# Queries and keys as pairs of 16-bit parts in an attention layer with a gated output

## The chip, the core and the metric

One NeuronCore of a Trainium2 chip runs the whole program. Its engines work side by side and meet at semaphores only: TensorE (PE) multiplies matrices into PSUM banks, ScalarE (ACT) applies functions, VectorE (DVE) and GpSimd (POOL) do elementwise work and reductions, and SyncE (SP) issues the DMAs. The metric is the device time of one execution in microseconds (us).

## The reference

The input x is 4 x 1024 x 128. It is normalised along its last axis, goes through causal attention with 16 heads of 64, and the projected result is multiplied by a gate and added to x:

```
xn = layernorm(x)
q, k, v = xn @ Wq + bq, xn @ Wk + bk, xn @ Wv + bv      # 16 heads of 64
att = softmax(mask(q @ k.T / 8)) / 8
s = concat_heads(att @ v) @ proj
g = silu(xn @ quantize_int4(kernel) + bias + (xn @ a) @ b)
out = x + s * g
```

## The kernel before

The work is cut into 32 units: a unit is one batch and one pair of heads (u // 8 is the batch, u % 8 the pair). Five programs, one for each engine, run through the same units. The order of each is written out: the tables AT, V_AT and ONCE give every step a time, `program` sorts them, and each engine works its list strictly in that order, waiting at semaphores. A step of unit u stands at 20 u plus its table entry. The times only make the order; nothing on the chip waits for them.

Precision is kept by splitting: a number is a high part plus a low part, and a product is three matmuls (or two, with the parts stacked along the contraction). For queries and keys the parts are four-byte "fp32r" tiles. For each unit:

- **qk.** PE makes four PSUM banks, Q and K in two halves of 512 tokens, both heads in one bank (rows 0 to 63 are one head, 64 to 127 the other; three matmuls each, L792 to L794). ACT takes the high part out, one head at a time, with the bias added (L537). DVE takes the low part out, also head by head (L705). K's low part goes straight to rows 64 to 127 of KA, Q's to QB. SP copies Q's high part to the lower half of QA (L391) and K's high part to KB (L395), 512 KB each for both heads. So KA holds K high over K low, QA holds Q high twice, and KB and QB hold K high and Q low with one more row.
- **max.** For the maximum of each score row PE makes the causal scores from QA and KA alone (L875, 24 matmuls of 128 to 512 columns), and DVE reduces them out of the bank (L623, L626). The 128 x 8 maxima of a head are transposed on PE (maxT, L898), negated by DVE (neg_max, L747) and put as one row under QB by a DMA (L407); KB has ones in that row, so that the score matmul subtracts the maximum.
- **score.** 20 pieces of 128 keys by up to 512 queries (PIECES), each a pair of matmuls, KA with QA (L819) and KB with QB (L820), into two alternating banks. ACT exponentiates a bank into one of four slots (L508, with the scale 1/8 as an immediate number), POOL clears what lies above the diagonal in eight of the pieces (L493), ACT makes the 16-bit high part (L519, "split") and POOL the low part (L449).
- **pv.** PE multiplies the parts by V's parts, 240 matmuls of 65 columns or less (L850), into two banks; DVE divides (L638, L643).
- **the rest.** z is transposed (L904), copied by ACT (L551) and projected (L910); the gate takes three matmuls and short steps on DVE, POOL and ACT; the output row goes out.

The "turn" banks, four of PSUM's eight, are shared by qk, max, V, transposes, projection and gate; `deal_banks` gives a matmul the bank that its reader frees first. V is made once for four units. At the start of a batch DVE takes the statistics of x (L654) and POOL normalises it (L474); weights of pair 2 and up are loaded, transposed and split during the first units.

Of the kernel before, what the change touches and what calls it, by code (L numbers as in the profile page):

```python
# [36 lines left out]
for _i in range(4, T):  # L37
# [5 lines left out]
TINY = 1.0e-34  # L43
GAIN = 32.0
# [10 lines left out]


# [3 lines left out]
        "score": (-0.66, 0.51, 1.36, 1.97, 2.61, 3.99, 4.69, 4.84, 7.28, 7.96, 10.88, 11.43, 12.4, 13.53, 14.41,  # L60
            15.03, 15.38, 16.5, 17.39, 18),
        "pv": (5.61, 6.33, 7.35, 8.86, 9.57, 11.52, 12.34, 12.76, 13, 14.57, 15.33, 15.94, 17.01, 18.94, 18.94,
            21.39, 21.47, 21.47, 22.91, 22.91),
        "max": (-9.99, -9.84, -8.71, -8.49, -7.37, -6.65, -6.65, -6.11, -5.47, -5.2, -5.02, -4.7, -3.66, -2.13,
            -1.77, -1.25, 0.54, 1.26, 1.9, 2.05, 3.29, 4, 4.68, 4.81),
        "maxT": (-3.27, 7.71),
        "qk": (-20.55, -16.97, -15.34, -10.49),
        "zT": (18.27, 26.88),
        "proj": (28.99,),
        "gate": (21.66,),  # L70
    },
    "act": {
        "score": (-0.72, 3.48, 3.48, 3.62, 4.6, 5.52, 6.36, 6.47, 7.85, 8.2, 9.72, 11.88, 11.88, 12.95, 14.83, 15.03,
            15.32, 16, 17.84, 18.66),
        "split": (3.55, 3.8, 4.14, 4.31, 5.42, 6.62, 8, 8.22, 8.46, 12.07, 12.2, 12.68, 12.68, 13.73, 15.03, 15.71,
            17.44, 17.99, 19.23, 20.95),
        "qk": (-20.19, -14.38, -12.75, -11.68),
        "zT_copy": (18.41, 26.73),
        "g_exp": (24.69,),
    },  # L80
    "dve": {
        "max": (-12.05, -11.95, -11.16, -11.01, -8.93, -8.53, -8.53, -8.41, -8.11, -7.58, -7.58, -7.13, -4.97, -2.87,
            -2.03, -1.79, 0.14, 0.91, 1.23, 1.77, 2.99, 3.58, 3.75, 3.93),
        "qk_lo": (-18.96, -15.86, -13.58, -11.12),
        "z": (4.56, 12.91, 15.5, 22.57),
        "neg_max": (-5.05, 5.24),
        "g_y": (22.1,),
        "out": (27.41,),
        "g_div": (24.74,),
    },  # L90
    "pool": {
        "score": (-1.22, -0.65, -0.21, -0.03, 0.19, 4.86, 6.9, 7.4, 7.97, 10.01, 11.48, 11.78, 11.78, 11.99, 11.99,
            12.01, 15.55, 15.74, 16.5, 17.56),
        "split": (0.61, 1.51, 1.51, 3.09, 6.48, 6.93, 8.73, 10.2, 11.01, 12, 12.57, 13.83, 13.83, 13.83, 15, 16.1,
            16.62, 16.62, 18.68, 19.13),
        "g_low": (21.33,),
        "g_den": (24.13,),
        "g_silu": (27.55,),
        "out": (30.94,),
    },  # L100
    "sp": {
        "qk": (-47.55, -47.39, -37.63, -36.66),
        "neg_max": (-31.33, -26.3),
        "out": (24.49,),
# [5 lines left out]
        "v": (4.89, 11.45),  # L110
    },
    "act": {
        "v1": (6.61, 9.81),
    },
    "dve": {
        "v2": (4.55, 10),
# [79 lines left out]
def attention_kernel(nc, x, Wq, bq, Wk, bk, Wv, bv, proj, kern, bias, lora_a, lora_b, out):  # L196
# [6 lines left out]
    with ctx:  # L203
# [583 lines left out]
        def _(pe):  # L787
# [8 lines left out]
            def item(kind, u, n):  # L796
                turn, b, pair, par = (kind, u, n), u // HP, u % HP, u % 2
                if kind == "score":
                    h, k = n // NPC, n % NPC
                    ps = score_ps[n % 2]  # L800
                    if k == 0:
# [5 lines left out]
                        if h == 0:  # L807
                            wait(pe, kB_filled, u, 1)
# [172 lines left out]
```

## Time and profile before

| | us |
|---|---|
| median of 3 runs | 1008.67 (1007.53 to 1009.14) |
| profiled execution | 1009.46 |
| its span, first to last instruction | 1007.7 |
| PE busy | 965.9 (96%) |
| PE weight loads busy | 813.5 (81%) |
| ACT busy | 897.4 (89%) |
| POOL busy | 867.5 (86%) |
| DVE busy | 823.1 (82%) |

The time of the profiled execution is its span and 1.8 us around it. Matmuls are pipelined: a record's length holds the way through the array, and the next one starts before it ends. What a matmul costs PE is the distance to the next start. On ACT, too, a record may reach into the next.

### The profile page before, as it was taken

The numbers are of one execution on the slowest core, as the hardware profiler recorded it, in microseconds if no ns is written. First come the engines' busy times: TensorE is split into PE (matmuls) and PEld (weight loads), VectorE is DVE, ScalarE is ACT, GpSimd is POOL, SyncE is SP. The second block draws the span as 40 slices with busy tenths as digits, with TensorE's granted clock in tenths as the row PEclk, the third lists the DMA queues.
The fourth block names the chain that finished last, engine by engine and source line by source line (L and its number), as shares of the span: only waits on it lengthen the run. The fifth ranks groups of instructions, "written<-read, shape, count | busy, mean of one in ns | idle before, by whom it ended". The sixth has DMA issues, their size and how long they took to land.

```text
span 1007.7 us, 31513 instructions
## 1 busy us (share of the span) xinstructions
PE 965.9 (96%) x11554; PEld 813.5 (81%) x11554; DVE 823.1 (82%) x2196; ACT 897.4 (89%) x1779; POOL 867.5 (86%) x1195
## 2 busy tenths in 40 slices
PE   4799989999999998999999999999999999999996
PEld 3578868888888886888888888788888888888875
DVE  7998877888888896888888897888888888888861
ACT  3599978999999996999999998899999999999984
POOL 2288898888898988889888899988889998899996
PEclk9899998999999998999999999999999999999997
DMA  5122211222212122111222211122211212222100
GB/s 121 27 55 49 46 28 30 47 47 47 46 28 42 47 47 46 29 41 26 47 46 47 65 34 37 26 47 46 47 39 30 41 31 47 46 47 46 34 18 7
DMA packets 24089, 42.29 MB, mean 42 GB/s; under 512 B 6768, under 2 KB 19840, under 8 KB 19840
## 3 DMA queue, kind: packets, MB, share of 16 engines
q1 hardware_dynamic: 23936, 40.28, 19.2%
q8 instruction: 92, 1.51, 0.6%
q14 instruction: 61, 0.50, 0.2%
HBM read 4.36 MB, written 2.10 MB: 6 GB/s over the span
## 4 chain that ended last, share of the span: by engine, by line
PE 82%; POOL 6%; DVE 3%; issue 3%; ACT 0%; DMA 0%; POOLq 0%; DVEq 0%; ACTq 0%
PE bank L850 21%; PE bank L875 14%; PE bank L819 14%; PE bank L820 12%; PE bank L910 5%; PE bank L792 4%; PE bank L793 4%; PE bank L794 4%; POOL p_lo L449 3%; PE bank L904 2%; POOL xn L474 1%; DVE bank L623 1%; DVE KA L705 1%; PE bank L898 1%; POOL probs L493 0%
## 5 line engine op out<-in xcount | busy, mean ns | idle before, releaser
L449 POOL TENSOR_TENSOR p_lo<-probs,p_hi 128x512 f16<-128x512 f32 (+1 forms) x640 | 672.4, 1068 | 23.8 <-ACT p_hi L519 21.3
L508 ACT ACTIVATE probs<-bank 128x512 f32<-128x512 f32 (+1 forms) x640 | 346.3, 552 | 50.4 <-PE bank L820 31.4
L519 ACT ACTIVATE p_hi<-probs 128x512 f16<-128x512 f32 (+1 forms) x640 | 356.4, 582 | 8.0 <-POOL probs L493 6.8
L850 PEld LDWEIGHTS bank<-V,p_hi 128*128 128x128 f16 x5120 | 247.3, 99 | 87.8 <-issue 62.6
L850 PE MATMUL bank<-V,p_hi 128*128 128x65 f16 (+1 forms) x5120 | 294.6, 195 | 4.7 <-POOL p_lo L449 4.6
L623 DVE CUSTOM_DVE_ANT_0 bank<-bank,causal 128x128 f32<-128x128 f32 (+3 forms) x512 | 252.1, 497 | 38.4 <-PE bank L875 12.5
L819 PE MATMUL bank<-QA,KA 128*128 128x512 f32 (+3 forms) x768 | 281.1, 374 | 2.3 <-ACT probs L508 1.5
L850 PE MATMUL bank<-V,p_lo 128*128 128x65 f16 x2560 | 277.1, 194 | 0.0
L875 PE MATMUL bank<-KA,QA 128*128 128x512 f32 (+3 forms) x768 | 262.6, 370 | 10.5 <-DVE out_sb L755 5.4
L820 PE MATMUL bank<-QB,KB 65*128 65x512 f32 (+3 forms) x768 | 267.6, 348 | 0.0
L850 PEld LDWEIGHTS bank<-V,p_lo 128*128 128x128 f16 x2560 | 237.2, 98 | 0.0
L626 DVE TENSOR_REDUCE mx_half<-bank 128x1 f32<-128x512 f32 x256 | 176.1, 688 | 63.5 <-PE bank L875 59.7
L493 POOL TENSOR_SCALAR_AFFINE_SELECT probs<-probs 128x128 f32<-128x128 f32 (+1 forms) x384 | 125.2, 330 | 73.3 <-ACT probs L508 71.7
L875 PEld LDWEIGHTS bank<-KA,QA 128*128 128x128 f32 x768 | 139.8, 192 | 32.0 <-DVE out_sb L755 6.0
L819 PEld LDWEIGHTS bank<-QA,KA 128*128 128x128 f32 x768 | 146.9, 191 | 16.1 <-ACT probs L508 3.1
L820 PEld LDWEIGHTS bank<-QB,KB 65*128 65x128 f32 x768 | 146.6, 191 | 9.5
L705 DVE SCALAR_TENSOR_TENSOR KA<-bank,b_all,KA 64x512 fp32r<-64x512 f32 x128 | 95.8, 749 | 3.3 <-ACT KA L537 0.3
L705 DVE SCALAR_TENSOR_TENSOR QB<-bank,b_all,QA 64x512 fp32r<-64x512 f32 x128 | 95.4, 745 | 1.4 <-ACT QA L537 0.4
L537 ACT ACTIVATE KA<-bank,b_all 64x512 fp32r<-64x512 f32 x128 | 87.4, 683 | 6.2 <-PE bank L794 4.3
L537 ACT ACTIVATE QA<-bank,b_all 64x512 fp32r<-64x512 f32 x128 | 87.4, 683 | 4.4 <-PE bank L794 0.7
L910 PE MATMUL bank<-pj,zT 128*128 128x128 f32 x512 | 66.7, 285 | 1.8 <-ACT zT L551 1.8
L910 PEld LDWEIGHTS bank<-pj,zT 128*128 128x128 f32 x512 | 61.3, 196 | 2.3 <-issue 1.4
(109 smaller groups left out, 1028.0 us busy)
## 6 DMA issues: line engine op xcount, KB each, us to landing
QA<-QA SPq DMA_DIRECT2D x32, 512.0 KB, 4.2
KB<-KA SPq DMA_DIRECT2D x32, 512.0 KB, 4.6
out_dram<-out_sb SPq DMA_DIRECT2D x32, 64.0 KB, 4.3
x_sb<-in_L_attn_x_dram SPq DMA_DIRECT2D x3, 512.0 KB, 6.0
QB<-neg_max SPq DMA_DIRECT2D x63, 4.0 KB
x_sb<-in_L_attn_x_dram SPq DMA_DIRECT2D x2, 256.0 KB, 3.5
w_nat<-in_L_attn_Wq_dram SPq DMA_DIRECT2D x8, 64.0 KB, 2.6
w_nat<-in_L_attn_Wk_dram SPq DMA_DIRECT2D x8, 64.0 KB, 2.1
```

Of the source, the lines that this page charges most:

```text
L449: inc(pool.tensor_tensor(out=p_lo[:, n % PART_SLOTS, P:P + cols], in0=probs[:, n % SLOTS, 0:cols], in1=p_hi[:, n % PART_SLOTS, P:P + cols] ...
L508: inc(nc.scalar.activation(probs[:, n % SLOTS, 0:cols], score_ps[n % 2][:, 0:cols], ACT.Exp, scale=1.0 / SCALE), probs_ready)
L519: inc(nc.scalar.activation(p_hi[:, n % PART_SLOTS, P:P + cols], probs[:, n % SLOTS, 0:cols], ACT.Copy), p_hi_ready)
L537: inc(nc.scalar.activation(dst, turn_bank(turn)[h * D:(h + 1) * D, :], ACT.Identity, bias=b_all[:, which, head:head + 1]), hi_ready)
L623: ins = nc.vector.tensor_tensor_reduce(out=ps, in0=ps, in1=causal[:, HALF - keys:HALF], scale=1.0, scalar=LOW, op0=ALU.add, op1=ALU.max, a ...
L626: ins = nc.vector.reduce_max(to, ps, AX.X)
L705: ins = nc.vector.scalar_tensor_tensor(out=lo, in0=turn_bank(("qk", u, n))[h * D:(h + 1) * D, :], scalar=b_all[:, which, u % HP * 2 + h:u ...
L819: mm(dst, KA[:, par, h, keys], QA[:, par, h, queries], start=True, stop=False)
L820: last = mm(dst, KB[:, par, h, keys], QB[:, par, h, queries], start=False, stop=True)
L850: last = mm(dst if v.shape[-1] == D + 1 else dst[:, 0:D], p, v, start=first, stop=x == len(products) - 1 and (j == i or j == i + 1), skip_ ...
L875: inc(mm(ps[:, 0:keys], QA[:, par, h, i * P:(i + 1) * P], KA[:, par, h, key0:key0 + keys], start=True, stop=True), maxes_ready)
L910: last = mm(ps[:, 0:E], zT[:, c, :, :].rearrange("p h a -> p (h a)"), pj[:, c * E:(c + 1) * E], start=c == 0, stop=c == 7)
```

## The change

- Q and K are written as two 16-bit parts (F16). So that they fit, rows of Wq and Wk and their biases are scaled first: for each pair of heads DVE takes the largest absolute value of each row of weights with its bias (w_max), POOL, PE and DVE make from it a bound that all partitions share (w_prod, w_bound), POOL the scales (w_scale), and ACT multiplies the weights and the bias column by them, before PE transposes the weights. The bias columns are loaded beside the weights, 512 bytes each, in DMAs of their own.
- The exponential undoes the scaling: its scale is now a column in memory for the pair of heads (score_scale), and the gain of 32, which was part of the row of maxima, is a bias column (ln_gain).
- ACT and DVE take both heads out of a bank in one instruction (128 partitions) into QH, KH, QL and KL, one buffer each, and SP copies the parts to where the matmuls want them: twelve copies of 128 KB in place of two of 512 KB. K comes ahead of Q (WHICH).
- The row of maxima has two 16-bit parts, so neg_max is two DVE instructions and two DMAs, and KB and QB have 66 rows. KB's last two hold 4096, and the maxima are divided by it.
- The first max matmul of a unit waits for all high parts and K's low part to be copied; the first score matmul waits for Q's low part and both rows.
- All tables of the order are new.

```diff
+QK_TOP = 2.0 ** 10
+MAX_UNIT = 2.0 ** 12
+
+WHICH = (1, 1, 0, 0)
...
+        "score": (-0.17, -0.17, 0.51, 1.58, 2.71, 3.58, 3.8, 5.39, 5.39, 9.2, 11.17, 12.37, 12.41, 13.23, 15.18,
+            15.63, 16.93, 17.68, 18.79, 18.98),
...
+        "max": (-8.63, -7.9, -7.59, -7.59, -7.26, -6.76, -5.78, -5.58, -5.18, -4.55, -4.26, -4.26, -2.75, -2.33,
+            -1.91, -0.85, -0.85, 0.27, 1.08, 1.17, 2.69, 3.32, 3.65, 3.67),
+        "maxT": (-2.08, 5.09),
+        "qk": (-20.4, -19.75, -15.4, -15.4),
...
+        "qk": (-28.1, -18.61, -14.03, -11.63),
+        "neg_max": (-4.35, 7.52),
+        "out": (54.46,),
+        "lo": (-27.72, -14.52, -8.73, -8.73),
...
-        QA = sb("QA", [P, 2, 2, S], F32R)
-        KA = sb("KA", [P, 2, 2, S], F32R)
-        QB = sb("QB", [D + 1, 2, 2, S], F32R)
-        KB = sb("KB", [D + 1, 2, 2, S], F32R)
+        QA = sb("QA", [P, 2, 2, S], F16)
+        KA = sb("KA", [P, 2, 2, S], F16)
+        QB = sb("QB", [D + 2, 2, 2, S], F16)
+        QH, KH = sb("QH", [P, S], F16), sb("KH", [P, S], F16)
+        QL, KL = sb("QL", [P, S], F16), sb("KL", [P, S], F16)
+        KB = sb("KB", [D + 2, 2, 2, S], F16)
...
-                    sp.dma_start(w_nat[:, pair % 2, i, :], w_rows[i][pair * P:(pair + 1) * P, :]
+                    rows = slice(pair * P, (pair + 1) * P)
+                    sp.dma_start(w_nat[:, pair % 2, i, 0:E], w_rows[i][rows, :]).then_inc(w_loaded[pair % 2], 16)
+                    sp.dma_start(w_nat[:, pair % 2, i, E:E + 1], b_rows[i][rows, :], allow_slow_non_contiguous=True
...
+                    wait(sp, scores_ready, u - 1, 0)
+                    wait(sp, hi_ready, u, 2)
+                    for h, rows in enumerate(heads):
+                        copy(KA[0:D, par, h, :], KH[rows, :], kH_filled)
+                        copy(KB[0:D, par, h, :], KH[rows, :], kH_filled)
+                elif (kind, n) == ("lo", 1):
+
+                    wait(sp, lo_ready, u, 2)
+                    for h, rows in enumerate(heads):
+                        copy(KA[D:P, par, h, :], KL[rows, :], kL_filled)
+                elif (kind, n) == ("qk", 3):
+
                     wait(sp, hi_ready, u, 4)
-                    inc(sp.dma_start(QA[D:P, par, :, :].bitcast(F32), QA[0:D, par, :, :].bitcast(F32)), qA_filled)
-                elif (kind, n) == ("qk", 3):
-
-                    wait(sp, hi_ready, u, 8)
-                    inc(sp.dma_start(KB[0:D, par, :, :].bitcast(F32), KA[0:D, par, :, :].bitcast(F32)), kB_filled)
+                    for h, rows in enumerate(heads):
+                        copy(QA[0:D, par, h, :], QH[rows, :], qH_filled)
+                        copy(QA[D:P, par, h, :], QH[rows, :], qH_filled)
+                elif (kind, n) == ("lo", 3):
+
+                    wait(sp, lo_ready, u, 4)
+                    for h, rows in enumerate(heads):
+                        copy(QB[0:D, par, h, :], QL[rows, :], qL_filled)
...
+                    wait(sp, neg_max_ready, u, 2 * n + 2)
+                    for part in range(2):
+                        inc(sp.dma_start(QB[D + part:D + part + 1, par, n, :], neg_max[:, n, part, :]), max_row[n])
...
+                elif kind == "w_prod":
+
+                    wait(pool, w_max_ready, u, 1)
+                    pool.tensor_scalar(w_prod[:, u % 2, 0:1], w_max[:, 0:1], TINY_ROW, None, ALU.max).then_inc(s["w_step"], 1)
+                    pool.wait_ge(s["w_step"], u + 1)
+                    inc(pool.tensor_tensor(out=w_prod[:, u % 2, 1:2], in0=w_prod[:, u % 2, 0:1], in1=w_max[:, 1:2], op=ALU.mult), w_prod_ready)
+                elif kind == "w_scale":
+
+                    wait(pool, w_rec_ready, u, 2)
+                    wait(pool, w_scaled, u, 0)
+                    pool.tensor_scalar(score_scale[:, u:u + 1], w_rec[:, 1:2], (E + 1) / (SCALE * QK_TOP), None, ALU.mult
+                                       ).then_inc(s["score_scaled"], 1)
+                    pool.tensor_scalar(w_scale[:, 0:1], w_rec[:, 0:1], QK_TOP / (E + 1), None, ALU.mult
+                                       ).then_inc(s["score_scaled"], 1)
+                    pool.wait_ge(s["score_scaled"], 2 * (u + 1))
+                    inc(pool.tensor_tensor(out=w_scale[:, 1:2], in0=w_prod[:, u % 2, 0:1], in1=w_rec[:, 2:3], op=ALU.mult), w_scale_ready)
...
-                                             scale=1.0 / SCALE), probs_ready)
+                                             bias=ln_gain[:, 0:1], scale=score_scale[:, u % HP:u % HP + 1]), probs_ready)
...
-                    for h in range(2):
-                        dst = (QA, KA)[which][0:D, par, h, half * HALF:(half + 1) * HALF]
-                        head = u % HP * 2 + h
-                        inc(nc.scalar.activation(dst, turn_bank(turn)[h * D:(h + 1) * D, :], ACT.Identity,
-                                                 bias=b_all[:, which, head:head + 1]), hi_ready)
+                    if half == 0:
+
+                        wait(act, lo_ready, u, n + 2 - 4)
+                        wait(act, (qH_filled, kH_filled)[which], u, 0)
+                    inc(nc.scalar.activation((QH, KH)[which][:, half * HALF:(half + 1) * HALF], turn_bank(turn)[:, :],
+                                             ACT.Identity, bias=b_all[:, which, u % HP:u % HP + 1]), hi_ready)
...
+                elif kind == "w_scale":
+
+                    wait(act, w_scale_ready, u, 1)
+                    for i in range(2):
+                        inc(nc.scalar.activation(b_all[:, i, u:u + 1], w_nat[:, u % 2, i, E:E + 1], ACT.Copy,
+                                                 scale=w_scale[:, i:i + 1]), w_scaled)
+                        inc(nc.scalar.activation(w_nat[:, u % 2, i, 0:E], w_nat[:, u % 2, i, 0:E], ACT.Copy,
+                                                 scale=w_scale[:, i:i + 1]), w_scaled)
...
-                    wait(dve, hi_ready, u, 2 * (n + 1))
-                    for h in range(2):
-                        hi = (QA, KA)[which][0:D, par, h, cols]
-                        lo = (QB[0:D, par, h, cols], KA[D:P, par, h, cols])[which]
-                        ins = nc.vector.scalar_tensor_tensor(out=lo, in0=turn_bank(("qk", u, n))[h * D:(h + 1) * D, :],
-                                                             scalar=b_all[:, which, u % HP * 2 + h:u % HP * 2 + h + 1],
-                                                             in1=hi.bitcast(F32),
-                                                             op0=ALU.add, op1=ALU.subtract)
+                    wait(dve, hi_ready, u, n + 1)
+                    if half == 0:
+
+                        wait(dve, (qL_filled, kL_filled)[which], u, 0)
+                    ins = nc.vector.scalar_tensor_tensor(out=(QL, KL)[which][:, cols],
+                                                         in0=turn_bank(("qk", u, n))[:, :],
+                                                         scalar=b_all[:, which, u % HP:u % HP + 1],
+                                                         in1=(QH, KH)[which][:, cols],
+                                                         op0=ALU.add, op1=ALU.subtract)
...
-                    inc(nc.vector.tensor_scalar(neg_max[:, n, :], turn_bank(("maxT", u, n))[0:T, 0:P], -1.0, SCALE * math.log(GAIN),
-                                                ALU.mult, ALU.add), neg_max_ready)
+                    ps = turn_bank(("maxT", u, n))[0:T, 0:P]
+                    inc(nc.vector.tensor_scalar(neg_max[:, n, 0, :], ps, -1.0 / MAX_UNIT, None, ALU.mult), neg_max_ready)
+                    wait(dve, neg_max_ready, u, 2 * n + 1)
+                    inc(nc.vector.scalar_tensor_tensor(out=neg_max[:, n, 1, :], in0=ps, scalar=-1.0 / MAX_UNIT,
+                                                       in1=neg_max[:, n, 0, :], op0=ALU.mult, op1=ALU.subtract), neg_max_ready)
...
-                            wait(pe, max_row[h], u, 1)
+                            wait(pe, max_row[h], u, 2)
                         if h == 0:
-                            wait(pe, kB_filled, u, 1)
+                            wait(pe, qL_filled, u, 2)
...
-                        last = mm(dst, KB[:, par, h, keys], QB[:, par, h, queries], start=False, stop=True)
+                        last = mm(dst, KB[0:D + 2, par, h, keys], QB[0:D + 2, par, h, queries], start=False, stop=True)
...
-                        if n in (0, 4):
-
-                            wait(pe, lo_ready, u, 4 if n else 3)
                         if n == 0:
-                            wait(pe, qA_filled, u, 1)
+                            wait(pe, kH_filled, u, 4)
+                            wait(pe, kL_filled, u, 2)
+                            wait(pe, qH_filled, u, 4)
...
```

w_max and w_bound on DVE are one reduction of 128 x 258, one of 1 x 128, one short multiplication and two short reciprocals for each pair; w_bound on PE is one transpose and one matmul of a single column.

## Rows read from the trace of the kernel before

**Rows 1.** Busy time by stretch: stretch, length, each engine's busy time, PE's clock, DMA.
```profile
500.00:600.00 100.00, 100.00 (x1238) 85.19 (x1235) 87.37 (x238) 94.92 (x190) 90.08 (x124) 1.00 0.22 46
```

**Rows 2.** The chain that ended last, share of the span by engine.
```profile
PE 82%; POOL 6%; DVE 3%; issue 3%; ACT 0%; DMA 0%; POOLq 0%; DVEq 0%; ACTq 0%
```

**Rows 3.** The same chain in order of time: start, length, engine and line.
```profile
388.19 4.76 issue x2
...
452.79 2.56 DMA QB<-neg_max
...
502.75 0.74 PE bank L850 x24
...
510.81 1.87 PE bank L910 x16
...
540.09 1.87 PE bank L910 x16
```

**Rows 4.** Timeline of PE: start, length, line, operation, tiles, shape.
```profile
501.26 0.45 PE L875 MATMUL bank<-KA,QA 128*128 128x512 f32 x1
501.55 0.40 PE L819 MATMUL bank<-QA,KA 128*128 128x512 f32 x1
...
506.38 0.39 PE L875 MATMUL bank<-KA,QA 128*128 128x512 f32 x1
506.61 0.39 PE L819 MATMUL bank<-QA,KA 128*128 128x512 f32 x1
...
509.87 0.28 PE L820 MATMUL bank<-QB,KB 65*128 65x128 f32 x1
509.98 0.33 PE L819 MATMUL bank<-QA,KA 128*128 128x256 f32 x1
```

**Rows 5.** Timeline of ACT.
```profile
513.41 1.39 ACT L537 ACTIVATE KA<-bank,b_all 64x512 fp32r<-64x512 f32 x2 [0.17 <-PE bank L794]
514.71 0.51 ACT L519 ACTIVATE p_hi<-probs 128x384 f16<-128x384 f32 x1
...
515.79 0.69 ACT L526 ACTIVATE V<-bank,v_scale 128x512 f16<-128x512 f32 x1
516.38 0.48 ACT L508 ACTIVATE probs<-bank 128x384 f32<-128x384 f32 x1
...
522.66 0.60 ACT L508 ACTIVATE probs<-bank 128x512 f32<-128x512 f32 x1
523.15 0.62 ACT L519 ACTIVATE p_hi<-probs 128x512 f16<-128x512 f32 x1
```

**Rows 6.** Groups of instructions by form: count | busy us, mean ns | idle before.
```profile
L508 ACT ACTIVATE probs<-bank 128x512 f32<-128x512 f32 x384 | 225.0, 594 | 23.5 <-PE bank L820 16.2 <-POOL p_lo L449 3.1 <-issue 0.2
L705 DVE SCALAR_TENSOR_TENSOR KA<-bank,b_all,KA 64x512 fp32r<-64x512 f32 x128 | 95.8, 749 | 3.3 <-ACT KA L537 0.3
L526 ACT ACTIVATE V<-bank,v_scale 128x512 f16<-128x512 f32 x64 | 44.1, 691 | 11.8 <-PE bank L794 11.5
L564 ACT ACTIVATE xT_hi<-bank 128x512 fp32r<-128x512 f32 x8 | 4.8, 595 | 13.0 <-PE bank L930 13.0
```

**Rows 7.** Timeline of all engines around one row of maxima.
```profile
523.50 0.28 PE L898 MATMUL bank<-ident,mx 128*8 128x128 f32 x1
523.81 0.28 DVE L747 TENSOR_SCALAR neg_max<-bank 8x128 fp32r<-8x128 f32 x1 [0.22 <-PE bank L898]
524.12 0.65 SPq L407 DMA_DIRECT2D QB<-neg_max  x1
...
526.59 0.48 PE L819 MATMUL bank<-QA,KA 128*128 128x512 f32 x1
```

**Rows 8.** DMA issues of the page: count, KB each, median us to landing.
```profile
KB<-KA SPq DMA_DIRECT2D x32, 512.0 KB, 4.6
```

**Rows 9.** Timeline of SP's queue: start, length of the issue.
```profile
2.78 0.74 SPq L375 DMA_DIRECT2D b_all<-in_L_attn_bq_dram  x1
...
514.83 0.51 SPq L395 DMA_DIRECT2D KB<-KA  x1
```

More of the change, by code:

```diff
@@ L71 @@
+        "maxT": (-2.08, 5.09),
+        "qk": (-20.4, -19.75, -15.4, -15.4),
+        "zT": (19.25, 26.44),
+        "proj": (30.6,),
+        "gate": (19.98,),
     },
     "act": {
[L73 to L76, printed above, removed]
@@ L80 @@
+        "g_exp": (24.19,),
     },
     "dve": {
[L82 to L89, printed above, removed]
+        "max": (-9.38, -8.18, -7.69, -7.5, -7.43, -5.88, -5.74, -4.28, -4.28, -4.05, -3.88, -3.3, -3.25, -3.22,
+            -1.78, -1.48, 0.18, 1.63, 1.81, 2.67, 3.21, 3.25, 3.37, 3.74),
@@ L90 @@
+        "qk_lo": (-18.9, -17.94, -15.82, -15.34),
+        "z": (7.97, 16.07, 17.81, 23.5),
+        "neg_max": (-2.98, 3.89),
+        "g_y": (20.3,),
+        "out": (29.71,),
+        "g_div": (25.22,),
     },
     "pool": {
[L92 to L99, printed above, removed]
+        "score": (0.34, 0.7, 0.7, 1.08, 8.3, 8.54, 8.63, 8.63, 10.25, 10.47, 12.59, 13.27, 13.84, 16.68, 16.68,
+            16.68, 16.68, 17.41, 17.59, 18.46),
+        "split": (0.83, 2.82, 3.42, 6.94, 6.94, 8.03, 8.43, 10.51, 11.53, 12.95, 13.67, 14.26, 15.2, 16.57, 17.25,
+            17.39, 18.35, 18.35, 19.28, 20.48),
+        "g_low": (23.04,),
+        "g_den": (27.64,),
+        "g_silu": (30.29,),
@@ L211, in attention_kernel @@
         xT_lo = sb("xT_lo", [P, 2 * S], F32R)
-        w_nat = sb("w_nat", [P, 2, 2, E])
+        w_nat = sb("w_nat", [P, 2, 2, E + 1])
+        w_max = sb("w_max", [P, 2])
+        w_prod = sb("w_prod", [P, 2, 2])
+        w_top = sb("w_top", [1, 1])
+        w_rec = sb("w_rec", [P, 3])
+        w_scale = sb("w_scale", [P, 2])
+        score_scale = sb("score_scale", [P, HP])
+        ln_gain = sb("ln_gain", [P, 1])
         wT_hi = sb("wT_hi", [P, HP, 2, P], F32R)
@@ L314, in attention_kernel @@
         g_den_ready = sem("g_den_ready", 1)
-        qA_filled = sem("qA_filled", 1, weight=16)
-        kB_filled = sem("kB_filled", 1, weight=16)
-        max_row = [sem(f"max_row{h}", 1, weight=16) for h in range(2)]
+        qH_filled = sem("qH_filled", 4, weight=16)
+        kH_filled = sem("kH_filled", 4, weight=16)
+        qL_filled = sem("qL_filled", 2, weight=16)
+        kL_filled = sem("kL_filled", 2, weight=16)
+        max_row = [sem(f"max_row{h}", 2, weight=16) for h in range(2)]
         out_written = [sem(f"out_written{par}", 1, weight=16) for par in range(2)]
@@ L403, in item @@
-                    inc(sp.dma_start(QB[D:D + 1, 0, 0, HALF:S].bitcast(F32), neg_max[4:T, 0, :].bitcast(F32)), max_row[n])
+                    wait(sp, neg_max_ready, u, 2 * n + 2)
+                    for part in range(2):
+                        inc(sp.dma_start(QB[D + part:D + part + 1, 0, 0, HALF:S], neg_max[4:T, 0, part, :]), max_row[n])
                 elif kind == "neg_max":
-                    wait(sp, neg_max_ready, u, n + 1)
-                    inc(sp.dma_start(QB[D:D + 1, par, n, :].bitcast(F32), neg_max[:, n, :].bitcast(F32)), max_row[n])
+                    wait(sp, neg_max_ready, u, 2 * n + 2)
@@ L408, in item @@
+                    for part in range(2):
+                        inc(sp.dma_start(QB[D + part:D + part + 1, par, n, :], neg_max[:, n, part, :]), max_row[n])
                 elif kind == "w" and u + 2 < HP:
@@ L503, in item @@
                 if kind == "score":
+                    if u == 0 and n == 0:
+                        act.wait_ge(s["gain_ready"], 1)
                     wait(act, scores_ready, u, n + 1)
@@ L812, in item @@
                     if (u, n) == (0, FIRST_OF[1]):
-                        wait(pe, max_row[0], 0, 1)
+                        wait(pe, max_row[0], 0, 2)
                     wait(pe, probs_ready, u, n + 1 - 2)
@@ L878, in item @@
                     if kind == "qk":
-                        which, half = n // 2, n % 2
+                        which, half = WHICH[n], n % 2
                         if b == 0 and n == 0:
@@ L912, in item @@
                     elif kind == "w":
-                        pe.wait_ge(w_loaded[u % 2], (u // 2 + 1) * 32)
+                        wait(pe, w_scaled, u, 4)
                         for i in range(2):
-                            last = nc.tensor.transpose(ps[:, i * P:(i + 1) * P], w_nat[:, u % 2, i, :], ident[:, :])
+                            last = nc.tensor.transpose(ps[:, i * P:(i + 1) * P], w_nat[:, u % 2, i, 0:E], ident[:, :])
                     elif kind == "wv":
@@ L939, in item @@
                             last = mm(ps[:, 0:1], ones_row, v_max[0:1, 3:4], start=True, stop=True)
+                    elif kind == "w_bound":
+                        if n == 0:
+                            wait(pe, w_prod_ready, u, 1)
+                            last = nc.tensor.transpose(ps[0:1, 0:P], w_prod[:, u % 2, 1:2], ident[:, :])
+                        else:
+                            wait(pe, w_bound_used, u, 1)
+                            pe.wait_ge(s["ones_ready"], 1)
+                            last = mm(ps[:, 0:1], ones_row, w_top[:, :], start=True, stop=True)
                     elif kind == "gk":
```

140 lines of the change are left out of this document (88 added, 52 removed), and 49 rows, old and new, of the table ONCE.

## Prediction

> **What bounds the kernel now.** I read four views: busy time by stretch, the chain that ended last, the step from one instruction to the next on TensorE (PE), and the same on ScalarE (ACT).
>
> The stretch 500 to 600 us is steady state [rows 1]: PE is busy all of it at the full granted clock (1.00, the 2.4 GHz level), ACT 95%, GpSimd (POOL) 90%, VectorE (DVE) 87%. The chain is PE for 82% of the span [rows 2]: PE sets the pace and waits for almost nothing. One unit (one pair of heads of one batch; there are 32) is the distance between two projections, 540.09 - 510.81 = 29.28 us [rows 3]. A busy PE is not PE at its peak, so I take PE's cost from the steps between starts.
>
> In those 29.28 us stand 24 "max" matmuls (L875) and 24 pairs for the scores (L819, L820): 72 matmuls, all four-byte, in six like sets of twelve: six of 512 columns, two each of 384, 256 and 128. A 512 steps on in 0.23 us (506.38 to 506.61), but one that stands behind the short 16-bit matmuls needs 0.29 (501.26 to 501.55), and a 128 needs 0.11 (509.87 to 509.98) [rows 4]. With 384 at 0.175 and 256 at 0.12 on the line between, a set is 6 x 0.23 + 2 x 0.175 + 2 x 0.12 + 2 x 0.11 = 2.2 us, six are 13.2, and about fourteen starts behind 16-bit matmuls add 14 x 0.06 = 0.8: 14.0 us, half of the unit. The other 15.3 (the matmuls with V, the projections, the transposes) are not touched.
>
> **The change, part by part, for one unit.**
>
> PE. The 72 matmuls become 16-bit. The only 16-bit ones in the trace have 65 columns, 24 in 0.74 us [rows 3], 31 ns each. At full clock 65 columns are 27 ns, so 4 ns are fixed, and 512 columns would take 213 + 4 = 217 ns, 384 164, 256 111, 128 57. A set is 1302 + 328 + 222 + 114 ns = 1.97 us, six are 11.8, and the late starts go, since 24 loads of 16-bit weights kept step with 31 ns. PE: 29.28 - 14.0 + 11.8 = 27.1, which I take, as the 16-bit row is the nearest. The other end: if wide 16-bit matmuls step no faster than 0.23, only the 128s and the late starts gain, 29.28 - 12 x 0.05 - 0.8 = 27.9.
>
> ACT, queries and keys. Eight evictions of 64 partitions become four of 128. A pair takes 1.30 us from its start to the next instruction (513.41 to 514.71), the like V eviction (128x512 to 16 bits) 0.59 (515.79 to 516.38) [rows 5]: 4 x (1.30 - 0.59) = 2.8 us less.
>
> ACT, exponentials. All 20 get a per-partition scale (score_scale) and a per-partition bias (ln_gain) read from memory, where an immediate scale stands now. A 512-wide copy without such an operand takes 595 ns and the exponential 594; the V eviction, with one, takes 691 [rows 6]. In steps it is 0.49 (522.66 to 523.15) against 0.59 [rows 5]. So one operand costs about 0.095 us. Nothing in the trace has two. Ends: the second is free, 20 x 0.095 = 1.9 us; or each also ends the overlap with its neighbour, as in the evictions of keys, where two took 1.30 (0.65 each against 0.49), 20 x 2 x 0.16 = 6.4. I take twice the V row, 20 x 0.19 = 3.8. The Trainium skill ("ScalarE: Activation LUTs", What ACT_TABLE_LOAD costs) gives an activation with immediates 186 ns + 0.833 ns a column and adds about 93 ns for each [128,1] operand; the row agrees for one (96 ns), no run here shows two, and by the page it would be an estimated 20 x 0.186 = 3.7.
>
> ACT in sum: 0.949 x 29.28 = 27.8 us busy now [rows 1]; - 2.8 + 3.8 = 28.8. Records of neighbours overlap by 0.1 us (594 ns against a step of 0.49), but not where ACT waits next; so busy time overstates what a saturated ACT needs, by about as much as it idles now, 1.5 us, if a wait and an end that nothing covers are of like size (my assumption). Its floor is 27.3 to 28.8. **ACT passes PE**, and half of PE's gain is not cashed.
>
> DVE: eight subtractions of 64 partitions become four of 128, of the same length each, 0.749 us [rows 6], 3.0 us less, and two more short ones for the second part of the row maximum, 0.28 each [rows 7]: 25.6 - 2.4 = 23.2. No bound. POOL's steady work stays at 0.90 x 29.28 = 26.4.
>
> DMA. Two copies of 512 KB (4.6 us to land [rows 8]) become twelve of 128 KB, and each row of maxima becomes two. An issue holds SP for 0.51 us, a row's for 0.65 [rows 7, 9]: 12 x 0.55 + 4 x 0.7 + 0.6 = 10 us of a unit, no bound. Two chains matter. First, Q: after the last eviction, four issues (2.2) and a landing of at most 4.6, 5.5 to 6.5 us, before the first max matmul may go. Between the two PE has scores 7 to 10, four products with P, two of V and the projection, 6 us or more: hidden, with little over. Second, the row: now transpose 523.50, neg_max 523.81, issue 524.12, first score 526.59 [rows 7], and a row has been seen to hold the chain for 2.56 us [rows 3]. After: 0.3 + 0.3 + 0.3 + 0.7 (second issue) + 2.56 = 4.2 us, and PE's order leaves it about 3.7 us of work (three maxes, two scores, three products, the zT transposes, one qk): PE is 0.5 short, 27.6 in all. ACT has over 5 us of its own there (two exponentials, four splits, zT and a qk), so while ACT sets the pace it hides this; if ACT were free, PE would pay it.
>
> The pace: PE 27.6, ACT 27.3 to 28.8, POOL 26.4. I take the middle of ACT's floor, **28.0**. That is 1.3 us a unit, and some 30 of the 32 gain it (first and last are start and drain): - 39.
>
> Added once. Seven pairs of weights get scaled inside the first six units: four small activations, five POOL and four DVE operations each. No single one can pass a whole 512 exponential's step of 0.49; half of that gives 1.0 on ACT and 1.2 on POOL a pair: + 6 (ends 2 and 12). Start: the queue gets a slow bias load in each pair of weights (0.74 us to issue [rows 9]) in front of later loads, + 1; the four Q copies and the second row + 2: + 3 (ends 0 and 7). Boundaries of batches: today one costs about 5 us (4.76 of issue in the chain [rows 3]) when POOL does the normalisation; POOL's slack falls from 2.9 to 1.5 a unit, so + 1.5 at each of three: + 4.
>
> Sum against the profiled execution, 1009.46 (span 1007.7 and 1.8 around it; the median of the runs is 1008.67, 0.8 less): 1009.5 - 39 + 6 + 3 + 4 = 983.5, or 983 in terms of the median.
>
> **Rivals.**
>
> A, PE's whole gain comes through: the second operand is free and ACT's ends are hidden, so ACT's floor is 27.8 - 2.8 + 1.9 - 1.5 = 25.4, and the pace is PE's, 27.1 with the row hidden. 30 x 2.2 = 66 less, 13 back: 956. For it: PE is the only engine at 100% now. Against: the V row.
>
> B, slower: each exponential loses its overlap besides paying for two operands (6.4 us). ACT's floor is 27.8 - 2.8 + 6.4 = 31.4, less 1.5 is 29.9: 0.6 to 2.1 us a unit over today, 1009 + 30 x 0.6 + 13 = 1040 at the low end, 1085 at the high one. It decides from 0.27 us per exponential on: there even ACT's low floor, 23.5 + 5.4, reaches 28.9, whose gain the 13 us added once eat. For it: the pairs of keys (0.65 a piece). Against: their second half reads other partitions, and the V eviction keeps its overlap (691 long, step 0.59).
>
> C, no change worth the name: ACT, PE and POOL stand within 2 us of each other, with two score banks and four slots between them; if ACT keeps waiting for the others as it does now, 1.5 us a unit, the pace is its high end, 28.8: 30 x 0.5 = 15 less, 13 back: 1007, and 1000 to 1015 around it.
>
> D, the change does not do what it says for PE: 16-bit wide matmuls step as before (27.9, and + 0.5 for the row): pace 28.4, 1009 - 26 + 13 = 996. [...]
>
> **Chances.** Forecast 0.5, A 0.17, B 0.11, C 0.12, D 0.1. The time is the likeliest's, 983, its own range 965 to 1000. For 8 in 10 I go to 950 (A) and 1015 (C). A change below 0.2% (2 us) can't be told here from none. Faster: the forecast, A, D and a third of C, 0.81; same, a third of C, 0.04; slower: B and the last third, 0.15.
>
> **What would show it.** Forecast right: exponentials of 512 at about 0.78 us; ACT at 97% or more in steady state and first in the chain, PE below it at 95%; a unit near 28.0. A 512 score matmul stepping 0.217 behind anything confirms PE's part, 0.23 speaks for D. PE idle ahead of the first score on the row's DMA, or ahead of the first max on the Q copies, for over 1 us a unit would mean that a DMA chain decides, which I hold to be hidden. An exponential below 0.7 us gives A, a step near 0.8 gives B. Wrong outright: a unit above 29.3 with ACT below 95%.

## The result, and the profile after

| | before | after |
|---|---|---|
| median, us | 1008.31 (6 runs, 1007.53 to 1009.14) | 999.27 (6 runs, 994.6 to 1003.29) |
| ratio | | 0.9912 [0.9887, 0.9938] |
| profiled execution, us | 1009.46 | 994.6 |
| its span, us | 1007.7 | 992.9 |

The change gains 9 us where 26 were forecast. The six runs after lie 0.9% apart, those of before 0.16%, and the profiled execution of after is the fastest of the six.

Kernel after, busy time by stretch (stretch, length, busy PE, PEld, DVE, ACT, POOL, PE's clock, DMA share, GB/s), the answer to [rows 1]:

```profile
500.00:600.00 100.00, 96.88 (x1236) 69.45 (x1235) 75.98 (x231) 96.19 (x179) 93.26 (x128) 1.00 0.30 71
700.00:800.00 100.00, 98.76 (x1268) 71.22 (x1267) 75.06 (x215) 98.74 (x185) 93.78 (x131) 1.00 0.28 65
```

Kernel after, the chain that ended last by engine, the answer to [rows 2]:

```profile
PE 55%; ACT 13%; issue 10%; POOL 9%; DVE 6%; DMA 4%; SPq 3%; ACTq 0%; POOLq 0%; DVEq 0%
```

PE no longer holds the chain alone: 82% have become 55%, and ACT is at 99% in the second stretch. What is new is DMA and SP's queue (SPq) with 7% together; before, DMA had 0%.

Kernel after, ACT's groups by form (count, busy us, mean ns, idle before), the answer to [rows 6]:

```profile
L594 ACT ACTIVATE probs<-bank,ln_gain,score_scale 128x512 f32<-128x512 f32 x384 | 295.6, 793 | 9.2 <-POOL p_lo L517 4.8 <-PE bank L935 3.7 <-issue 0.2
L622 ACT ACTIVATE QH<-bank,b_all 128x512 f16<-128x512 f32 x64 | 46.5, 727 | 1.1 <-PE bank L909 1.1
```

The exponential went from 594 ns to 793 with its two operands in memory.

Kernel after, timeline of PE, the answer to [rows 4]:

```profile
46.82 0.39 PE L934 MATMUL bank<-QA,KA 128*128 128x512 f16 x1
47.04 0.38 PE L935 MATMUL bank<-QB,KB 66*128 66x512 f16 x1
47.26 0.33 PE L934 MATMUL bank<-QA,KA 128*128 128x384 f16 x1
47.43 0.33 PE L935 MATMUL bank<-QB,KB 66*128 66x384 f16 x1
...
48.42 0.23 PE L934 MATMUL bank<-QA,KA 128*128 128x128 f16 x1
48.49 0.22 PE L935 MATMUL bank<-QB,KB 66*128 66x128 f16 x1
```

From start to start, a 16-bit matmul of 512 columns takes 0.22 us, one of 384 0.17, one of 128 0.07.

Where the time went is seen from projection to projection, the measure of [rows 3] (batch boundaries are units 3, 10, 11, 18 and 19):

| stretch | before | after | difference | forecast |
|---|---|---|---|---|
| up to unit 0's projection | 82.3 | 89.3 | +7.0 | +3 |
| units 1 to 5 | 156.1 | 156.6 | +0.6 | 5 x -1.3 + 6 + 1.5 = +1.0 |
| units 6 to 9, 12 to 17, 20 to 26 | 497.7 | 482.9 | -14.8 | 17 x -1.3 = -22.1 |
| units 10, 11, 18, 19 | 129.4 | 126.8 | -2.6 | 4 x -1.3 + 3 = -2.2 |
| units 27 to 31 | 135.6 | 130.6 | -5.0 | 4 x -1.3 = -5.2 |

In the profiled execution the miss is 10.7 us: 4.0 at the start, 7.3 in the seventeen steady units, -0.6 elsewhere. The median lies another 4.7 above this execution. The seventeen steady units are of two kinds: eight at 27.9 to 28.1, the pace that was forecast, and nine at 28.2 to 30.1.

Kernel after, the chain in order of time (start, length, what), through one unit of the first kind and into one of the second:

```profile
714.46 1.86 PE bank L1024 x16
...
742.50 1.87 PE bank L1024 x16
...
822.58 0.69 SPq L474
823.31 0.68 SPq L474
824.03 0.53 SPq L433
824.60 0.60 SPq L433
825.24 0.59 SPq L433
825.87 4.14 DMA QA<-QH
```

The first kind is 28.04 here, and no DMA stands in its chain. In the second the chain runs through SP's queue: two issues of a row of maxima (L474), then the issues of Q's high copies (L433), then the landing of the last.

Kernel after, timeline of ACT, SP and PE in one unit:

```profile
766.31 1.41 SPq L474 DMA_DIRECT2D QB<-neg_max  x2
766.57 0.74 ACT L622 ACTIVATE QH<-bank,b_all 128x512 f16<-128x512 f32 x1
...
767.76 2.44 SPq L433 DMA_DIRECT2D QA<-QH  x4
...
772.38 0.38 PE L935 MATMUL bank<-QB,KB 66*128 66x512 f16 x1
772.93 0.22 PE L989 MATMUL bank<-KA,QA 128*128 128x128 f16 x1 [0.17 <-DMA QA<-QH]
```

Q's last eviction ends at 767.31, and SP is still at the row until 767.72. The first max matmul starts at 772.93: the chain is 5.6 us long. PE's last score starts at 772.38 and steps 0.22, so PE had 5.3 us of work. Here it is 0.3 short. PE waits so eleven times in this execution, 2.39 us at the start and 0.17 to 1.14 in ten units:

```profile
PE bank L989 <- DMA QA<-QH: 9.3, 11, 2.4
```

(Kernel after, waits: engine and line, releaser: us in total, times, longest.)

Six of the nine longer units hold such a wait, and none of the eight others does (the three left, 12, 13 and 20, are long without one). In all six the landing of Q's last copy is long. In 23 of the 32 units it lands 2.3 to 2.4 us after its issue; the chain from the eviction's end to that landing is then about 4.6 us in a steady unit, under PE's 5.3. In the nine other units it takes 3.1 to 4.1 us, and eight of the eleven waits are there. The profile also books packets of 16 KB on a queue that it names "instruction", 92 in this execution, about one every 11 us. In each of the nine units one such packet starts within 1.5 us of the last copy's issue, and in none of the 23. Kernel after, DMA between the last issue and the landing, in a unit of the first kind (713.66 to 715.98) and of the second (825.87 to 830.01):

```profile
q1 hardware_dynamic: 288, 0.48, 89.1%
...
QA<-QH SPq DMA_DIRECT2D x1, 128.0 KB, 2.3
```

```profile
q1 hardware_dynamic: 349, 0.57, 59.0%
q8 instruction: 1, 0.02, 2.1%
...
QA<-QH SPq DMA_DIRECT2D x1, 128.0 KB, 4.1
```

(Of a queue: packets, MB, share of 16 DMA engines; of a copy: times, size, us to landing.) No run moves these packets at will, so that they cause the long landings rests on their coming together.

### The profile page after: what moved, and what is told of

Read it like the earlier page. It is cut to its first block, busy times and chain, and to the rows that moved or that the text cites. A ratio compares the mean times of both kernels' runs of the same rounds, so it can differ in the third digit from the quotient of the medians.

```text
span 992.9 us, 32073 instructions
## 1 busy us (share of the span) xinstructions
PE 921.3 (93%) x11578; PEld 652.6 (66%) x11578; DVE 726.1 (73%) x2173; ACT 904.9 (91%) x1683; POOL 878.8 (89%) x1236
## 4 chain that ended last, share of the span: by engine, by line
PE 55%; ACT 13%; issue 10%; POOL 9%; DVE 6%; DMA 4%; SPq 3%; ACTq 0%; POOLq 0%; DVEq 0%
PE bank L965 14%; PE bank L934 9%; PE bank L989 8%; PE bank L935 8%; ACT probs L594 6%; POOL p_lo L517 5%; ACT p_hi L605 5%; PE bank L907 4%; PE bank L1024 3%; PE bank L909 3%; PE bank L908 3%; DMA QA<-QH 3%; PE bank L1018 2%; DVE bank L716 2%; SPq L433 2%
## 5 line engine op out<-in xcount | busy, mean ns | idle before, releaser
L594 ACT ACTIVATE probs<-bank,ln_gain,score_scale 128x512 f32<-128x512 f32 (+1 forms) x640 | 466.9, 753 | 24.8 <-PE bank L935 12.3
L934 PE MATMUL bank<-QA,KA 128*128 128x512 f16 (+3 forms) x768 | 239.3, 329 | 24.9 <-ACT probs L594 19.5
L935 PE MATMUL bank<-QB,KB 66*128 66x512 f16 (+3 forms) x768 | 244.4, 328 | 0.0
L989 PE MATMUL bank<-KA,QA 128*128 128x512 f16 (+3 forms) x768 | 216.5, 330 | 11.4 <-DMA QA<-QH 9.3
L934 PEld LDWEIGHTS bank<-QA,KA 128*128 128x128 f16 x768 | 72.9, 98 | 97.7 <-ACT probs L594 64.8
L989 PEld LDWEIGHTS bank<-KA,QA 128*128 128x128 f16 x768 | 71.1, 98 | 76.9 <-issue 23.8
L935 PEld LDWEIGHTS bank<-QB,KB 66*128 66x128 f16 x768 | 75.3, 98 | 19.0 <-issue 0.3
L736 DVE TENSOR_TENSOR z<-bank,rden 128x256 f32<-128x256 f32 x128 | 54.4, 425 | 8.9
L907 PE MATMUL bank<-xT_hi,wT_hi 128*128 128x512 f32 x128 | 57.7, 451 | 0.2
L796 DVE SCALAR_TENSOR_TENSOR QL<-bank,b_all,QH 128x512 f16<-128x512 f32 x64 | 48.1, 751 | 13.3 <-ACT QH L622 13.3
```

Source lines behind the costliest of these rows:

```text
L594: inc(nc.scalar.activation(probs[:, n % SLOTS, 0:cols], score_ps[n % 2][:, 0:cols], ACT.Exp, bias=ln_gain[:, 0:1], scale=score_scale[:, u ...
L907: mm(out, w_hi, m_hi, start=True, stop=False, **kw)
L934: mm(dst, KA[:, par, h, keys], QA[:, par, h, queries], start=True, stop=False)
L935: last = mm(dst, KB[0:D + 2, par, h, keys], QB[0:D + 2, par, h, queries], start=False, stop=True)
L989: inc(mm(ps[:, 0:keys], QA[:, par, h, i * P:(i + 1) * P], KA[:, par, h, key0:key0 + keys], start=True, stop=True), maxes_ready)
```

## The experiments

My theory after the result: ACT's two operands set the floor of 27.95 a unit, the scaling costs at the start and in the first units, and something in the DMA chains (Q's copies or the second row) lifts other units above the floor. The rival: the 16-bit matmuls bring less than I took, whatever ACT does.

**e1_b_operands**: the kernel before, with the operands alone.

```diff
-                                             scale=1.0 / SCALE), probs_ready)
+                                             bias=exp_bias[:, 0:1], scale=exp_scale[:, u % HP:u % HP + 1]), probs_ready)
```

> The kernel before, whose exponentials alone read scale (1/8) and bias (0) from columns in memory; nothing else changes, the result neither. Theory (two operands in memory lengthen each of the 20 exponentials of a unit by 0.19 us, and that moves the pace from PE to ACT): ACT's work goes from 27.8 us busy a unit to 30.1 to 31.6, above PE's 29.3, so 1035 to 1080 us, the 512-wide exponential at 0.79. Rival (ACT has room for it and the new kernel is held by its DMA chains): the exponentials lengthen as well, but the time stays within 1008 to 1014.

Measured: 1050.06 us, ratio 1.0415 [1.0399, 1.043]. A steady unit is 30.66, by 1.4 longer. Kernel e1, ACT's exponential, and then its busy time by stretch:

```profile
L514 ACT ACTIVATE probs<-bank,exp_bias,exp_scale 128x512 f32<-128x512 f32 x384 | 292.8, 779 | 5.1 <-PE bank L826 3.0 <-POOL p_lo L453 0.6
```

```profile
700.00:800.00 100.00, 98.03 (x1172) 81.44 (x1172) 80.00 (x211) 99.23 (x181) 86.43 (x120) 1.00 0.17 36
```

779 against 594 ns, and ACT at 99%: the operands by themselves make ACT the bound, and cost 41 us there. Between e1 and the steady floor of the kernel after, 30.66 and 27.95, lie 2.7 us; 2.8 were forecast for the four evictions saved.

**e3_b_f16**: the kernel before, with nothing but 16-bit tiles (two copies, one row, no scaling). Nothing bounds Q and K here; they fit into 16 bits by the size of these inputs alone.

```diff
-        QA = sb("QA", [P, 2, 2, S], F32R)
+        QA = sb("QA", [P, 2, 2, S], F16)
...
-        neg_max = sb("neg_max", [T, 2, P], F32R)
+        neg_max = sb("neg_max", [T, 2, P], F16)
```

> The kernel before with QA, KA, QB, KB and the row of maxima declared 16-bit, and nothing else: no scaling, no new order, heads taken out one at a time, two copies of 256 KB, exponentials with immediates. PE's part of the change alone. Theory: PE 27.1, ACT 27.8 busy (26.3 to 27.8), so a pace near 27.5 and a start as before: 950 to 968 us. Rival (PE's gain can't be cashed without the new order, or wide 16-bit matmuls gain nothing): 995 to 1008.

Measured: 971.21 us, 0.9637 [0.9618, 0.9656], 3 us above what was expected. Most of its steady units are 27.87 to 27.91, as even as those of before, and ACT is at 98%. Kernel e3, stretch:

```profile
700.00:800.00 100.00, 98.75 (x1319) 70.47 (x1318) 87.41 (x237) 97.91 (x199) 94.50 (x132) 1.00 0.11 23
```

ACT and PE both stand near full here, and the chain that ended last has PE for 50%, POOL for 18%, DVE for 12% and ACT for 8%; which of them sets the 27.9 isn't shown. The type alone is worth 37 us, and the rest of the change gives 28 of them back.

**e2_a_immediate** and **e5_a_one_operand**: the kernel after, without both operands, and without the bias alone. So e2 leaves out the unscaling and the gain of 32, and e5 the gain.

```diff
-                                             bias=ln_gain[:, 0:1], scale=score_scale[:, u % HP:u % HP + 1]), probs_ready)
+                                             scale=1.0e-4), probs_ready)
```

(In e5 the scale column stays in place of the number.)

> The new kernel with an immediate scale and no bias column in the exponentials (the unscaling and the gain are left out of the computation; all else stays, the scaling of the weights too). Theory (ACT sets the pace through the operands): ACT gets back 20 x 0.17 = 3.4 us a unit, the pace falls from 28.2 to about 27.2, which PE and POOL allow: 970 to 980 us. Rival (the Q copies or the rows of maxima hold PE each unit): 993 to 1003 as before, with PE waiting for a DMA ahead of the first max or score. Second rival (POOL is the bound at 26.4 busy): no more than 5 us less.

> The new kernel with the scale column but without the bias column in the exponentials (the gain of 32, which the division takes out again, is left out). Theory: each operand costs its own 0.09 us, 1.7 us a unit: about half of what e2 gave, 984 to 991. Rival (it is the first operand that costs, the second is free): 995 to 1001.

Measured: e2 975.34, 0.9676 [0.965, 0.9701]; e5 978.95, 0.9711 [0.9693, 0.9729], better than expected. One operand is worth 20 us, the second only 4 more. With one the exponential is 690 ns, with none 598, so ACT gains the same again; but its busy share falls to 89% in e2 and the steady units stay at 27.2 to 29.0. In e2 PE waits for Q's copies fourteen times, 14.3 us in all.

**e4_a_unscaled** and **e6_a_scale_first**: the kernel after without the scaling of weights (all w_max, w_prod, w_bound and w_scale steps go, with immediates in the exponential), and with the scaling of the first pair alone (the two operands stay).

```diff
-                        wait(pe, w_scaled, u, 4)
+                        if u < 1:
+                            wait(pe, w_scaled, u, 4)
+                        else:
+                            pe.wait_ge(w_loaded[u % 2], (u // 2 + 1) * 64)
```

(This is e6; e4 has u < 0.)

> The new kernel without the scaling of the weights: no bounds, no scales, biases loaded straight to their column, exponentials with the immediate 1/8 and without the gain of 32; copies, two rows and order stay. Theory: the start is 5 us shorter, the first six units get their 0.9 us each back, and ACT falls by 3.4 us a unit: 955 to 970. Rival (DMA chains hold the pace): only start and first units, 982 to 992.

> The new kernel with the scaling kept for the first pair of heads alone; the other seven pairs go in unscaled, with the 1/8 in their score_scale column; both operands stay. Theory: the scaling of pairs 1 to 7 costs ACT and POOL the gain of the first six units, and pair 1 costs the start some: 6 to 9 us less, 990 to 993. Rival (the small operations hide in idle time): within 2 us of the new kernel.

Measured: e4 965.19, 0.9566 [0.955, 0.9582]; e6 995.84, 0.9877 [0.986, 0.9894], 3 above what was expected. In e6 units 1 to 5 take 150.9 us in place of 156.6, so seven pairs cost the 6 us that were forecast for them; but the median moves by 3.4 only, no more than the six runs of the kernel after scatter, as later units are of the second kind more often: PE waits thirteen times for Q's copies. Here too the landings of 3.3 us and more, ten now, are those with an "instruction" packet, and they stand in other units than in the kernel after. The first pair's steps stay, and so does the start (89.6).

**e7_a_one_row**: the kernel after with one row of maxima; the low part of each maximum is left out.

```diff
-                    for part in range(2):
+                    for part in range(1):
                         inc(sp.dma_start(QB[D + part:D + part + 1, par, n, :], neg_max[:, n, part, :]), max_row[n])
```

> The new kernel with one 16-bit row of maxima in place of two (the low part of the maximum is left out; it shifts whole rows of scores, which the division takes out): one DVE instruction, one DMA and one row of KB and QB less per head. Theory (ACT's own work covers the wait for the row): 0 to 4 us less, 995 to 999. Rival (PE waits for the second row's DMA each unit, 0.5 us and more): 12 to 20 us less.

Measured: 996.26, 0.9875 [0.9862, 0.9889]. That is 3 us, which the scatter of the kernel after (994.6 to 1003.3) can't tell from none. In the profiled executions the seventeen steady units fall from 482.9 to 478.6, while the start is 2.6 longer: with one issue less ahead of them, Q's copies are issued 0.4 us earlier, and PE waits for them six times in place of eleven. So the second row costs through Q's chain rather than by its own landing.

**e8_a_two_more_copies**: the kernel after, with two copies of 128 KB that nobody reads ahead of Q's.

```diff
+                    for h in range(2):
+                        copy(idle[:, h, :], QH[heads[h], :], idle_copied)
                     for h, rows in enumerate(heads):
                         copy(QA[0:D, par, h, :], QH[rows, :], qH_filled)
```

> The new kernel with two more copies of 128 KB a unit, into a tile that nobody reads, put ahead of the four copies of Q's high part on SP's queue, so that these are issued about 1.1 us later. Theory (the chain of Q copies has cover, though little): 0 to 8 us more, 999 to 1007. Rival (the chain of Q copies decides when a unit starts): 1.1 us on nearly every unit, 1025 to 1035.

Measured: 1028.74, 1.0191 [1.0165, 1.0216]. The steady units are now 28.6 and 29.5. Kernel e8, waits, and then the chain in order:

```profile
PE bank L996 <- DMA QA<-QH: 36.9, 30, 3.6
```

```profile
760.46 0.52 SPq L435
761.03 0.60 SPq L435
761.67 0.59 SPq L435
762.30 0.61 SPq L435
762.95 0.60 SPq L435
763.60 2.31 DMA QA<-QH
```

The first two issues are those of the added copies; Q's begin 1.2 us later for them (761.67 - 760.46). The kernel loses 29.5 us, 0.95 a unit, and PE waits thirty times in place of eleven. I had expected 0 to 8, and the run bore out the rival, that this chain decides: of 1.2 us not more than a quarter is covered over the whole run. In the units of 28.6 PE waits 0.7, so about half is covered there.

**e9_a_head_waits**: the kernel after; each head's first max matmul waits for its own head's copies alone.

```diff
-                            wait(pe, qH_filled, u, 4)
+                            wait(pe, qH_filled[0], u, 2)
+                        if n == NMX:
+                            wait(pe, qH_filled[1], u, 2)
```

> The new kernel with one semaphore for each head's copies of Q's high part: head 0's max matmuls wait for its own two copies, head 1's for theirs, where the first one waited for all four. The first max may so go two issues, about 1.2 us, earlier. Theory (ACT's pace is 27.95 a unit, and whatever is above it in the traced execution comes from the Q copies landing late): most units at 27.95, 8 to 12 us less, 986 to 991. Rival (the units above 27.95 come from elsewhere, POOL or the rows): 995 to 1001.

Measured: 991.46, 0.983 [0.9812, 0.9847]; four runs within 0.4%, all faster than the fastest of the kernel after. The seventeen steady units take 477.7 us in place of 482.9, and fourteen of them are 27.9 to 28.1. Kernel e9, the same wait, and then the stretch:

```profile
PE bank L992 <- DMA QA<-QH: 1.4, 2, 1.1
```

```profile
700.00:800.00 100.00, 98.90 (x1281) 71.37 (x1281) 76.37 (x219) 98.86 (x184) 93.74 (x129) 1.00 0.29 67
```

Two issues less in the chain, and it no longer decides; ACT does, at 99%. Eight last copies still take 3.3 to 4.1 us, but PE waits at only one of these.

**e10_a_early_x**: the kernel after, with the normalisation of x's second half moved ahead of the bounds of the weights on DVE and POOL (entries of their tables).

```diff
-(-70.3, "norm0", 0, 1)
+(-98.5, "norm0", 0, 1)
...
-(-75.02, "stats0", 0, 1)
+(-95.6, "stats0", 0, 1)
```

> The new kernel with DVE's normalisation of the second half of x, and POOL's step before it, moved ahead of the bounds of the weights in their lists; PE's order stays. Theory (a part of the later start is that the second half of x stands behind the weights' chain): its transposes start 1.5 us earlier, at 17.7 us, and the first projection with them: 1 to 2 us less, 996.5 to 998.5. Rival (the copies decide the start): no difference.

Measured: 998.89, 0.9907 [0.9885, 0.9929]: no difference. The second half of x is transposed 1.1 us earlier (18.04 against 19.16), and the first max matmul comes 0.4 earlier. The first projection is no earlier (89.9 against 89.3), so the order of these two steps is not what makes the start late.

**e11_a_three** and **e12_u_three**: the pieces together. e11 is the kernel after with the edits of e5, e7 and e9 and with the scaling; e12 is e4 with those of e7 and e9, without scaling: as in e3, nothing bounds Q and K there.

> The new kernel with one operand (no bias column, e5), one row of maxima (e7) and the waits by head (e9) together; the scaling stays. Theory: without ACT and the Q chain the pace goes to what PE needs, 27.1 to 27.3: 8 to 12 us under e5's 979, 967 to 971. Rival (e5 has cashed all there is): 976 to 979.

> The kernel of e4 (no scaling of the weights, immediates in the exponentials) with one row of maxima and the waits by head. Theory: 6 to 10 us under e4's 965, 955 to 959, the pace near 27.1. Rival (PE or POOL hold the pace already): 962 to 965.

Measured: e11 966.26, 0.958 [0.9561, 0.9599]; e12 951.35, 0.9433 [0.9419, 0.9448]. Kernel e11, stretch and chain:

```profile
700.00:800.00 100.00, 99.71 (x1320) 71.92 (x1319) 78.48 (x230) 95.44 (x188) 95.16 (x132) 1.00 0.24 56
```

```profile
PE 75%; POOL 10%; issue 6%; ACT 5%; DVE 4%; DMA 0%; POOLq 0%; ACTq 0%; DVEq 0%
```

Kernel e12, stretch:

```profile
700.00:800.00 100.00, 99.78 (x1326) 73.43 (x1325) 78.13 (x224) 91.41 (x187) 96.11 (x133) 1.00 0.29 67
```

PE is the bound again, at 27.3 (e11) and 27.2 (e12) a unit. Alone, the three edits of e11 gained 20.3, 3.0 and 7.8; together 33.0, a little more than their sum. Both beat the kernel after, and e12 is the fastest of all. What lies between e11 and e12 is the price of the scaling and its one operand: 15 us in the medians, 16.6 in the profiled executions, 4.9 of it at the first projection (87.3 against 82.4), 7.2 in units 1 to 5 and 4.5 over all the others.

## Why the prediction was right and wrong

**The operands: right.** 0.19 us were forecast for both, 0.20 measured (793 - 594; 779 - 594 = 0.185 in e1). That ACT passes PE and sets 28.0 a unit is what the undisturbed units show: 27.95, with ACT at 98.7%. The Trainium skill ("ScalarE: Activation LUTs", What ACT_TABLE_LOAD costs) adds about 93 ns for each [128,1] operand; for two that makes an estimated 186, and e1's 185 agrees.

**PE: right, nearly.** 27.1 was forecast, 27.2 is what e12 shows with PE at 99.8%; a step of 0.217 against 0.22. Rival D, that wide 16-bit matmuls step as before, falls with this. The row's own landing is hidden while ACT sets the pace, as the text had it: PE waits for it five times in the kernel after, 1.9 us in all.

**The chain of Q's copies: wrong, and the largest part of the miss that the trace places.** The step that failed is "6 us or more: hidden, with little over", set against a chain of 5.5 to 6.5. The cover is smaller: PE has 5.3 us of work in the unit shown. The chain is 4.6 us to the landing in most steady units, which is hidden with 0.7 over, and 5.4 to 6.5 in the nine units of the long landing, which is not. That these fall into the forecast 5.5 to 6.5 is luck: the text took the landing of the 512 KB copy as its bound, while a 128 KB copy lands in 2.3 us, except where an "instruction" packet comes with it. The text also left out that SP, in order, was still issuing the row of maxima when the last eviction ended, 0.4 us of every chain. e8 shows how little is left over, e9 that this wait is the cause: when two of the four issues leave the chain, 7.8 us of the median come back, and 5.2 of the 7.3 that the seventeen units had missed in the profile. The other 2.1 stand mostly in units next to a boundary (12, 17, 20), which e9 leaves at 28.6, 29.1 and 28.6. The spread between executions fits the same cause (0.9%, and 0.4% in e9), but no run singles out what makes one of them fast and another slow, and so the 4.7 us by which the median lies above the profiled execution stay unplaced. The mean granted clock goes with it (0.989 in the 994.6 execution, 0.978 in the 1003.29 one) and may be cause or effect.

**The start: mis-sized.** +3 was forecast (ends 0 and 7), +7.0 measured. The two rows of PE show where it is: the first max matmul of the kernel before

```profile
26.87 0.47 PE L875 MATMUL bank<-KA,QA 128*128 128x128 f32 x2 [1.28 <-DVE KA L705]
```

and of the kernel after

```profile
19.16 1.09 PE L1044 MATMUL bank<-ident,xn 128*128 128x128 f32 x4 [1.49 <-DVE xn L768]
...
37.20 1.20 PE L989 MATMUL bank<-KA,QA 128*128 128x128 f16 x5 [2.39 <-DMA QA<-QH]
```

are 10.3 us apart, of which 7.0 are left at the first projection. I had priced loads and copies, and nothing for the first pair's scaling steps. Without scaling, x's second half is transposed at 15.23 (e12) in place of 19.16, and the first projection comes 4.9 us earlier (e12 against e11) or 2.8 (e4 against after). With the new order and the twelve copies, but without scaling, with one row and with waits by head, the first projection comes at 82.4 (e12), as in the kernel before (82.3): those two cost nothing by themselves there. From e11 to the kernel after, 87.3 to 89.3, lie the second operand, the second row and the wait for all four copies; how these 2.0 us divide isn't settled. e10 excludes one candidate.

**The scaling of later pairs and the boundaries: right in sum.** +6 forecast, 5.7 by e6; the boundary units came out at -2.6 against -2.2. That a boundary costs about 5 us today was a rough reading: units 3, 11 and 19 of the kernel before are 7.6, 7.4 and 4.0 us longer than a steady one.

**The rivals.** A (956) needed a free second operand and falls with the 793 ns. B (1040 and up) names the price that e1 pays, but by less per exponential, and the evictions cover it. C forecast near the time (1007, from 1000) for another reason: it let ACT wait for PE and POOL as before, while ACT without the Q chain runs at 99%. The text named the sign of the true cause, PE idle ahead of the first max, for over 1 us a unit; PE was idle so for 0.17 to 1.14 us, in a third of the units.

## What to carry to other kernels

When an edit brings two in-order engines to nearly the same pace, every DMA chain between them needs its cover measured in the trace, from the end of the producer to the first work that waits, with what stands ahead of it in the issuing queue, and with the longest landing, not the median one: two issues of 0.6 us in such a chain were worth 8 us here in one direction and 30 in the other. One wait for all copies, where the first consumer needs half of them, can be split by one more semaphore. A per-partition operand is priced by the number of instructions that carry it: two on 640 exponentials took back 24 of the 37 us that the 16-bit type had won.

## What the runs showed of the hardware

- Weight loads of the score matmuls went from 191 ns a record to 98. PEld's groups by form, kernel before and kernel after:

```profile
L820 PEld LDWEIGHTS bank<-QB,KB 65*128 65x128 f32 x768 | 146.6, 191 | 9.5
```

```profile
L935 PEld LDWEIGHTS bank<-QB,KB 66*128 66x128 f16 x768 | 75.3, 98 | 19.0 <-issue 0.3
```

- A copy of 128 KB between partitions lands in 2.3 us by the page's median, one of 512 KB in 4.6 [rows 8]: a quarter of the size takes half the time, and SP needs an issue of about 0.6 us for each. The last of Q's four took 3.1 to 4.1 us in the nine units of the kernel after in which a 16 KB "instruction" packet started 0 to 1.5 us after its issue, and 2.3 to 2.4 in the other 23.
